# Attention ahead of a mixture of experts on one core: products for pairs of heads in column groups, maxima by single banks, another order on GpSimd, and loads in smaller parts

## The chip, the core and the metric

The kernel runs on one NeuronCore of a Trainium2 chip. Its engines work side by side, each through its own queue in order: TensorE (PE in the profile, its weight loads PEld) multiplies into PSUM, VectorE (DVE), ScalarE (ACT) and GpSimd (POOL) work on elements, SyncE (SP) issues DMAs. They wait for one another by semaphores. The metric is the device time in microseconds of one execution.

## What is computed

A residual layer on x of shape (4, 512, 512) in fp32: attention over a given context, then a mixture of eight experts. The attention's keys and values are the same array; its rows are 4 × 8 heads of 64 features.

```python
def attention(q, k, v, k_length):          # q = layernorm(x), k = v = ctx
    qh, kh, vh = (a.reshape(4, 8, 64, 512) for a in (q, k, v))
    s = SCALE * jnp.log(k_length.astype(jnp.float32))[:, None, None, None]
    attn = jax.nn.softmax(s * jnp.einsum('bhdq,bhdk->bhqk', qh, kh), axis=-1)
    return jnp.einsum('bhqk,bhdk->bhdq', attn, vh).reshape(4, 512, 512)

x = x + attention(_layernorm(x), ctx, ctx, lengths)
x = x + ffn(_layernorm(x), ...)             # top 2 of 8 experts by a sigmoid gate, and one shared
```

## The kernel before

**Tiles.** x has 2048 rows of 512. Sixteen tiles of 128 rows are sixteen pairs of heads: pair `i` holds the heads (i, 0) and (i, 1), counted from 0, so that the third head is (1, 0). Queries run along the 512 columns, keys too, in four chunks (`KC` = 4).

**One head, `p` of pair `i`.** fp32 values are split into a rounded part (`_hi`, type fp32r, one pass of TensorE) and a remainder (`_lo`). ScalarE rounds the key (`k_hl`, L414), the normalized query (`q_hi`, L420) and the key once more (`k_h1`, L422); GpSimd subtracts to get the remainders (`k_hl` L347, `q_f` L351, `q_lo` L355) and computes 1/sigma of the norm (`rstd`; two heads at once in `pair_sigma`, L317). TensorE first multiplies 128 queries by 512 keys four times for the greatest score of each query (`max_scores`, L672: two products into the two banks of `ps_max`, then one reduction by VectorE over both, `take_max` L555, then two more). `spread_row` (L685) turns the negated maxima into a row, which ScalarE copies into the query's remainder (`max_row`, L424), so that the scores come out with the maximum subtracted. `scores_high` (L696) and `scores_low` (L703) give the scores into the four banks of `ps_s`, ScalarE the exponents (`probs`, L435). `weigh_values` (L714) multiplies them in fp32 by a stationary matrix of 128 columns, 64 of values and 64 of ones, so that `ps_o[p]` holds the weighted values in 64 rows and the sums of the exponents in the other 64. An fp32 product of 512 columns is two MATMULs in the trace, an fp32r product one.

**A pair's end.** ScalarE copies the values out (`numerators`, L438), VectorE transposes the sums (`turn_sums`, L560), takes reciprocals of one column of each block, spreads them and multiplies (`normalize`, L568). GpSimd adds the result to x (`add_attention`, L362); VectorE's statistics, GpSimd's `tile_sigma` (L368) and ScalarE's `tile_norm` (L446) give the second norm, which is stored and, by blocks, transposed for the experts.

**Order.** It is written out by hand for each engine, as one `step(i, p)` a head, most of them in a loop over two pairs. TensorE in step (i, p): high scores of the next head, half the maxima of head (i + 1, p), low scores of the next head, the first product with the values of (i, p), the other maxima, three more products, the row. GpSimd in `pair(i)`: `queries(i+1, 1)`, `add_attention(i-1)`, `queries(i+2, 0)` with `pair_sigma(i+2)` at its head, `tile_sigma(i-1)`. ScalarE in a step: numerators, exponents, key, query and key again (`highs`, L409), the row, then a norm or a copy. VectorE: sums, maxima, statistics, maxima, and the rest; from the third pair on ScalarE and VectorE also split one of eleven pieces of the shared expert's weights a step. SyncE loads the rows of a pair once the previous heads' keys and queries are done (`load`, L226); x for the additions comes in two parts of 2 MB (`load_x1`, L263), the shared weights in one go after pair 3.

**Behind attention** `experts_block` begins: two last tiles of `x_hat` are turned on TensorE, the gate's logits are computed (four products in four column groups of 32, L1608), and the shared expert's groups start, then the routed ones. From there TensorE is busy to the end.

## Time and profile before

| | us |
|---|---|
| median of 3 runs (lowest, highest) | 674.04 (673.68, 674.24) |
| the profiled execution | 674.57 |
| its span | 672.8 |
| busy: TensorE / VectorE / ScalarE / GpSimd | 637.6 / 549.5 / 396.7 / 298.2 |
| products with the values, `ps_o` L725, 256 MATMULs | 120.3 |
| maxima, `qmax` L557, 64 reductions | 78.3 |

A row of the timeline names when an instruction began, how long it took, its engine, line and tiles, how many like it stand in a row, and in brackets how long its engine had been idle and what released it. The groups by line give the busy time, the mean ns of one and the idle time before them. The chain of waits is the work that ended last, each step followed back to what released it.

### The profile page before, as it was taken

The page shows a single profiled execution, that of the slowest core. Times are in us where ns is not written, and L with a number is a line of the kernel's source. Part 1 is how long each engine was busy: PE and PEld are TensorE (multiplying, and loading weights), DVE is VectorE, ACT ScalarE, POOL GpSimd, SP SyncE. Part 2 cuts the span into 40 slices and gives each one's busy share as a digit, 9 for nine tenths or more (in the row PEclk, how much of TensorE's full clock was granted, in tenths as well). Part 3 has the DMA queues.
Part 4 walks back from the last instruction along what each step waited for, and adds up shares of the span by engine and source line. Part 5 has one row for each costly group of instructions (what it writes and reads, how often), then busy time and mean ns, then how long its engine had stood idle before and what let it go on. Part 6 is the DMA issues. An engine that isn't in the chain of part 4 may idle for free.

```text
span 672.8 us, 13131 instructions
## 1 busy us (share of the span) xinstructions
PE 637.6 (95%) x3676; PEld 525.7 (78%) x3676; DVE 549.5 (82%) x902; ACT 396.7 (59%) x596; POOL 298.2 (44%) x394
## 2 busy tenths in 40 slices
PE   2799988999999998999999999999999999999997
PEld 1466556556666656998989999999999999999996
DVE  5367888898788785696798899899899899895897
ACT  4567788887878874323545655655655655664220
POOL 5357777777777732004144334535434434312000
PEclk9999999999999998999999999999999999999999
DMA  6467443434444411034789999999999999973892
GB/s 207 137 198 214 139 126 119 134 120 130 122 137 124 133 47 48 1 130 150 211 257 299 308 287 287 306 294 282 302 291 290 298 301 285 291 232 100 300 371 95
DMA packets 88543, 136.29 MB, mean 203 GB/s; under 512 B 10840, under 2 KB 48728, under 8 KB 88512
## 3 DMA queue, kind: packets, MB, share of 16 engines
q1 hardware_dynamic: 81152, 111.79, 54.3%
q0 software_dynamic: 7360, 24.12, 10.7%
q8 instruction: 15, 0.25, 0.2%
q14 instruction: 16, 0.13, 0.1%
HBM read 99.70 MB, written 20.97 MB: 179 GB/s over the span
## 4 chain that ended last, share of the span: by engine, by line
PE 57%; DVE 5%; issue 2%; ACT 1%; POOL 0%; DVEq 0%; ACTq 0%; POOLq 0%
PE ps_h L1573 12%; PE ps_h L1574 12%; PE ps_h L1575 12%; PE ps_y L1593 6%; PE ps_y L1594 6%; PE ps_y L1595 6%; PE ps_o L725 1%; DVE x L1439 1%; PE ps_r L1618 1%; DVE g_f L1253 1%; DVE x L1284 1%; PE ps_r L1651 1%; DVE x_lo L1240 0%; DVE g_lo L1262 0%; PE ps_s L701 0%
## 5 line engine op out<-in xcount | busy, mean ns | idle before, releaser
L1573 PE MATMUL ps_h<-x_hi,w_hi 128*128 128x256 f32 x744 | 210.4, 283 | 0.5 <-DVE g_f L1253 0.4
L1574 PE MATMUL ps_h<-x_lo,w_hi 128*128 128x256 f32 x744 | 209.9, 282 | 0.0
L1575 PE MATMUL ps_h<-x_hi,w_lo 128*128 128x256 f32 x744 | 209.1, 281 | 0.0
L1573 PEld LDWEIGHTS ps_h<-x_hi,w_hi 128*128 128x128 f32 x744 | 134.1, 180 | 4.8 <-issue 3.1
L1574 PEld LDWEIGHTS ps_h<-x_lo,w_hi 128*128 128x128 f32 x744 | 133.8, 180 | 1.3
L1575 PEld LDWEIGHTS ps_h<-x_hi,w_lo 128*128 128x128 f32 x744 | 134.7, 181 | 0.0
L725 PE MATMUL ps_o<-probs,v_t 128*128 128x512 f32 x256 | 120.3, 594 | 0.0
L557 DVE TENSOR_REDUCE qmax<-ps_max 128x2 fp32r<-128x1024 f32 x64 | 78.3, 1224 | 38.2 <-PE ps_max L681 36.3
L1053 POOL DMA_INDIRECT ys<-y_sb,slots_out x46 | 53.1, 1155 | 89.3 <-ACT y_sb L1164 74.4
L725 PEld LDWEIGHTS ps_o<-probs,v_t 128*128 128x128 f32 x256 | 48.8, 191 | 36.2 <-issue 31.9
L86 DVE TENSOR_TENSOR w_lo<-w_f,w_hi 128x1408 fp32r<-128x1408 f32 x48 | 75.7, 1618 | 1.3 <-ACT w_hi L75 1.3
L681 PE MATMUL ps_max<-k_hl,q_hi 128*128 128x512 f32 x128 | 52.4, 492 | 25.4 <-ACT q_lo L426 12.3
L1593 PE MATMUL ps_y<-w_hi,g_hi 128*128 128x512 f32 x186 | 74.7, 402 | 1.0 <-DVE g_lo L1262 0.9
L435 ACT ACTIVATE probs<-ps_s,s_pair 128x1024 f32<-128x1024 f32 x64 | 67.7, 1108 | 10.5 <-PE ps_s L709 6.2
L1594 PE MATMUL ps_y<-w_lo,g_hi 128*128 128x512 f32 x186 | 73.2, 394 | 0.0
L1595 PE MATMUL ps_y<-w_hi,g_lo 128*128 128x512 f32 x186 | 73.0, 393 | 0.0
L75 ACT ACTIVATE w_hi<-w_f 128x1408 fp32r<-128x1408 f32 x48 | 65.2, 1376 | 4.3 <-DMA w_f<-in_L_ffn_w_dram 3.8
L1164 ACT ACTIVATE y_sb<-ps_y 128x512 f32<-128x512 f32 x46 | 27.5, 599 | 67.7 <-PE ps_y L1595 67.7
L1123 ACT ACTIVATE x_hi<-xt 128x512 fp32r<-128x512 f32 x60 | 37.1, 633 | 49.8 <-DVE xt L50 49.8
L1043 POOL DMA_INDIRECT x_rows<-xn,slots_in x46 | 50.2, 1091 | 26.5 <-POOL slots_in L1039 19.5
L681 PEld LDWEIGHTS ps_max<-k_hl,q_hi 128*128 128x128 f32 x128 | 23.8, 198 | 45.9 <-issue 30.7
L1262 DVE TENSOR_TENSOR g_lo<-g_f,g_hi 128x256 fp32r<-128x256 f32 (+1 forms) x93 | 39.4, 424 | 11.2 <-ACT g_hi L1131 8.7
(164 smaller groups left out, 1117.1 us busy)
## 6 DMA issues: line engine op xcount, KB each, us to landing
w_f<-in_L_ffn_w_dram SPq DMA_DIRECT2D x46, 704.0 KB, 4.7
w_f<-in_L_ffn_w_dram SPq DMA_DIRECT2D x23, 512.0 KB
xt<-x_rows SPq DMA_DIRECT2D x176, 64.0 KB, 5.7
xd<-in_x_dram SPq DMA_DIRECT2D x64, 128.0 KB, 2.6
kd<-in_ctx_dram SPq DMA_DIRECT2D x64, 128.0 KB, 2.6
w_f<-in_L_ffn_w_dram SPq DMA_DIRECT2D x23, 192.0 KB
k_rows<-in_ctx_dram SPq DMA_DIRECT2D x64, 64.0 KB, 2.0
x<-in_x_dram SPq DMA_DIRECT2D x2, 2048.0 KB, 10.6
```

Source lines behind the costliest of these rows:

```text
L75: nc.scalar.activation(hi[:, :, :], f[:, :, :], ACT.Copy).then_inc(made, 1)
L86: eng.tensor_tensor(lo[:, :, :], f[:, :, :], hi[:, :, :].bitcast(F32), ALU.subtract).then_inc(made, 1)
L435: nc.scalar.activation(probs[p][:, c, :], ps_s[:, c, :], ACT.Exp, scale=s_pair[:, bass.ts(i, 1)]).then_inc(exp_done, 1)
L557: nc.vector.tensor_reduce(qmax[p][:, 2 * half:2 * half + 2], ps_max[:, :, :], AX.X, ALU.max).then_inc(max_taken, 1)
L681: last = nc.tensor.matmul(ps_max[:, j, :], q_hi[p][:, bass.ts(2 * half + j, P)], k_hl[p][:, :], start=True, stop=True)
L725: last = nc.tensor.matmul(ps_o[p][:, :], v_t[b][:, c, p:p + 2, :], probs[p][:, c, :], start=c == 0, stop=c == KC - 1)
L1573: nc.tensor.matmul(acc, hi[:, c, cols], x_hi[b][:, c, :], start=c == 0, stop=False)
L1574: nc.tensor.matmul(acc, hi[:, c, cols], x_lo[b][:, c, :], start=False, stop=False)
L1575: last = nc.tensor.matmul(acc, lo[:, c, cols], x_hi[b][:, c, :], start=False, stop=c == KC - 1)
L1593: nc.tensor.matmul(ps_y[j][:, :], g_hi[0:r, m, tokens], hi[0:r, m, :], start=m == 0, stop=False)
L1594: nc.tensor.matmul(ps_y[j][:, :], g_hi[0:r, m, tokens], lo[0:r, m, :], start=False, stop=False)
L1595: last = nc.tensor.matmul(ps_y[j][:, :], g_lo[0:r, m, tokens], hi[0:r, m, :], start=False, stop=m == MH - 1)
```

## The change

- `weigh_values` takes both heads of a pair together. The stationary matrix is 64 columns of values; head 0 writes rows 0 to 63 of the one bank `ps_o`, head 1 rows 64 to 127. The ones have left `v_t`.
- `sum_up` computes the sums apart, into `ps_d`: four products with 32 columns of ones, one for each head and each of two chunks, in the four groups of 32 rows, twice a pair. `turn_sums` transposes them once a pair, `add_halves` adds the two parts by a product with `half_sum`, `invert` takes the reciprocals from PSUM.
- A pair's products stand half a pair later: chunks 0 and 1 in step (i, 1), 2 and 3 in step (i + 1, 0). Four `probs` buffers are needed; two of them lie in `xt` and `x_rows`, which are free until later. Additions and second norms move by up to a pair, and three last tiles are left for TensorE in place of two.
- `take_max` reduces one bank; `max_scores` fills the two banks in turn. The row now goes to bank 1.
- ScalarE rounds the key before the exponents. GpSimd computes `pair_sigma` before `queries(i + 2, 0)` and the addition after it.
- x for the additions is loaded in eight parts of 512 KB, the first behind the loads of pair 1, the others and the three weights between later pairs.

```diff
@@ SyncE @@
-        load_x1(slice(0, NT // 2))
         load(1, 1)
-
+        load_x1(1)
+        load_x1(0)
...
         load(2, 0)
-        load_x1(slice(NT // 2, NT))
+        load_x1(2)
         load(3, 1)
-        for n, w in enumerate((dram["sw1"], dram["sw3"], dram["sw2"])):
-            load_part(sp, weights, n, w, w_landed[n])
...
+        load_weight(0)
+        load(4, 0)
+        load_x1(3)
+        load_weight(1)
...
@@ VectorE, one step @@
-            if within(i, p, -1):
-                turn_sums(*((i - 1, 1) if p == 0 else (i, 0)))
             if within(i, p, 2):
                 take_max(i + 1, p, 0)
+            if p and within(i, p, -3):
+                turn_sums(i - 1)
...
             if within(i, p, 2):
-                take_max(i + 1, p, 1)
-            if p == 0 and within(i, p, -1):
+                for c in range(1, KC):
+                    take_max(i + 1, p, c)
+            if p and within(i, p, -3):
+                invert(i - 1)
                 normalize(i - 1)
...
@@ ScalarE, one step @@
+            prepared = (i + 1, 1) if p == 0 else (i + 2, 0)
+            if within(i, p, 3):
+                keys_high(*prepared)
             if within(i, p, 1):
-                exponents(*((i, 1) if p == 0 else (i + 1, 0)))
+                exponents(*((i, 1, b) if p == 0 else (i + 1, 0, 1 - b)))
             if within(i, p, 3):
-                highs(*((i + 1, 1) if p == 0 else (i + 2, 0)))
+                queries_high(*prepared)
...
@@ TensorE @@
+        def weigh_values(i, b, c):
+
+            if c == 0:
+                pe.wait_ge(v_made, i + 1)
+                if not isinstance(i, int) or i >= 1:
+                    pe.wait_ge(numer_made, i)
+            if c % 2 == 0:
+                pe.wait_ge(exp_done, 4 * i + 3 + c // 2)
+            for p in range(2):
+                nc.tensor.matmul(ps_o[head_rows[p], :], v_t[b][:, c, p, :], probs[b][p][:, c, :], start=c == 0,
+                                 stop=c == KC - 1)
...
+            pe.wait_ge(sums_turned, i + 1)
+            nc.tensor.matmul(ps_d[:, 0:L // 32], half_sum[:, :], sums_t[:, 0:L:32], start=True,
+                             stop=True).then_inc(sums_added, 1)
...
+        def sum_up(i, b, half):
+
+            if half == 0:
+                if not isinstance(i, int) or i >= 1:
+                    pe.wait_ge(recip_made, 2 * i - 1)
...
+            for p in range(2):
+                for j in range(2):
+                    at = (2 * p + j) * 32
+                    last = nc.tensor.matmul(ps_d[at:at + 32, :], ones_f[:, 0:32], probs[b][p][:, 2 * half + j, :],
+                                            start=half == 0, stop=half == 1)
```

What this makes of the instructions is shown at three places. The first is TensorE in the middle of attention, one step: `ps_s` are the scores, `ps_max` the maxima (the row where `qmax` is read), `ps_o` and `ps_d` the products with the exponents. Before:

```order
L701 MATMUL ps_s<-q_hi,k_hl 128x512 x4
L681 MATMUL ps_max<-k_hl,q_hi 128x512 x2
L709 MATMUL ps_s<-q_lo,k_h 128x512 x4
L725 MATMUL ps_o<-probs,v_t 128x512
L681 MATMUL ps_max<-k_hl,q_hi 128x512 x2
L725 MATMUL ps_o<-probs,v_t 128x512 x3
L689 MATMUL ps_max<-neg_ident,qmax 1x128 x4
```

and now, in a step of a second head:

```order
L715 MATMUL ps_max<-k_hl,q_hi 128x512
L734 MATMUL ps_s<-q_hi,k_hl 128x512 x4
L715 MATMUL ps_max<-k_hl,q_hi 128x512
L742 MATMUL ps_s<-q_lo,k_h 128x512 x4
L715 MATMUL ps_max<-k_hl,q_hi 128x512 x2
L762 MATMUL ps_d<-sums_t,half_sum 128x16
L756 MATMUL ps_o<-probs,v_t 64x512 x4
L775 MATMUL ps_d<-probs,ones_f 32x512 x4
L722 MATMUL ps_max<-neg_ident,qmax 1x128 x4
```

The first maximum has moved ahead of the scores, all products with the exponents stand behind the last maximum, and they are eight narrow ones and a small one where four wide ones were.

The second is GpSimd in `pair(1)`, from the query's remainder of head (2, 1) to that of head (3, 0). Before:

```order
L355 TENSOR_TENSOR q_lo<-q_f,q_hi 64x512
L364 TENSOR_TENSOR x<-x,attn 128x512
L321 TENSOR_SCALAR var_e<-mv 128x1
L324 TENSOR_TENSOR rstd<-var_e,minus_half 128x2
L328 TENSOR_SCALAR rstd<-mv,rstd 128x2
L332 COPY rstd<-rstd 64x2
L333 COPY rstd<-rstd 64x2
L347 TENSOR_TENSOR k_hl<-kd,k_hl 64x512
L351 TENSOR_SCALAR q_f<-xd,rstd 64x512
L355 TENSOR_TENSOR q_lo<-q_f,q_hi 64x512
```

and now:

```order
L371 TENSOR_TENSOR q_lo<-q_f,q_hi 64x512
L339 TENSOR_SCALAR var_e<-mv 128x1
L342 TENSOR_TENSOR rstd<-var_e,minus_half 128x2
L346 TENSOR_SCALAR rstd<-mv,rstd 128x2
L350 COPY rstd<-rstd 64x2
L351 COPY rstd<-rstd 64x2
L363 TENSOR_TENSOR k_hl<-kd,k_hl 64x512
L367 TENSOR_SCALAR q_f<-xd,rstd 64x512
L371 TENSOR_TENSOR q_lo<-q_f,q_hi 64x512
L380 TENSOR_TENSOR x<-x,attn 128x512
```

The same ten instructions; the addition (`x<-x,attn`) has moved from the second place to the last.

The third is TensorE at the end of attention; behind the branch stands the experts' part. Before:

```order
L701 MATMUL ps_s<-q_hi,k_hl 128x512 x4
L709 MATMUL ps_s<-q_lo,k_h 128x512 x4
L725 MATMUL ps_o<-probs,v_t 128x512 x8
L1553 UNCONDITIONAL_BRANCH
L1608 MATMUL ps_l<-xt,gate_t 32x512 x8
```

and now:

```order
L762 MATMUL ps_d<-sums_t,half_sum 128x16
L756 MATMUL ps_o<-probs,v_t 64x512 x4
L775 MATMUL ps_d<-probs,ones_f 32x512 x4
L756 MATMUL ps_o<-probs,v_t 64x512 x4
L775 MATMUL ps_d<-probs,ones_f 32x512 x4
L1625 UNCONDITIONAL_BRANCH
L1698 MATMUL ps_h<-ident,x_hat 128x128 x4
L1680 MATMUL ps_l<-xt,gate_t 32x512 x4
L762 MATMUL ps_d<-sums_t,half_sum 128x16
L1680 MATMUL ps_l<-xt,gate_t 32x512 x4
```

A tile of `x_hat` is turned before the first logits, and the last addition of the sums' halves stands between the logits.

## Rows read from the trace of the kernel before

**Rows 1.** Table by stages: window, its length, PE, PEld, DVE, ACT, POOL, clock.

```profile
202.00:236.00 34.00, 31.99 (x112) 20.68 (x112) 27.63 (x39) 28.30 (x40) 25.44 (x37) 1.00 0.40 126
...
252.00:269.00 17.00, 15.22 (x98) 10.12 (x97) 10.22 (x45) 7.54 (x14) 4.25 (x15) 0.83 0.14 50
```

**Rows 2.** Chain of waits, one step of TensorE: start, length, what.

```profile
237.31 1.12 PE ps_s L701 x4
...
238.89 0.94 PE ps_s L709 x4
239.83 0.86 PE ps_o L725 x2
...
241.16 2.57 PE ps_o L725 x6
243.73 0.24 PE ps_max L689 x4
```

**Rows 3.** Timeline of TensorE: start, length, instruction, idle before it.

```profile
160.33 0.70 PE L681 MATMUL ps_max<-k_hl,q_hi 128*128 128x512 f32 x2 [0.69 <-ACT q_lo L426]
```

**Rows 4.** Timeline of ScalarE in the same pair.

```profile
158.24 0.82 ACT L420 ACTIVATE q_hi<-xd,rstd 128x512 fp32r<-128x512 f32 x1 [1.50 <-POOL rstd L333]
...
163.65 0.63 ACT L414 ACTIVATE k_hl<-kd 128x512 fp32r<-128x512 f32 x1
```

**Rows 5.** Timeline of GpSimd, from 136 to 165 us.

```profile
136.92 1.50 POOL L351 TENSOR_SCALAR q_f<-xd,rstd 64x512 f32<-64x512 f32 x1 [0.21 <-POOL k_hl L347]
...
150.22 1.27 POOL L347 TENSOR_TENSOR k_hl<-kd,k_hl 64x512 fp32r<-64x512 f32 x1 [0.56 <-ACT k_hl L414]
...
159.88 0.76 POOL L351 TENSOR_SCALAR q_f<-xd,rstd 64x512 f32<-64x512 f32 x1 [0.21 <-POOL k_hl L347]
...
163.49 0.26 POOL L314 TENSOR_SCALAR rstd<-mv,rstd 128x1 f32<-128x1 f32 x1 [0.21 <-POOL rstd L311]
164.43 1.27 POOL L347 TENSOR_TENSOR k_hl<-kd,k_hl 64x512 fp32r<-64x512 f32 x1 [0.68 <-ACT k_hl L414]
```

**Rows 6.** Timeline of VectorE beside the first of them.

```profile
137.18 0.68 DVE L652 TENSOR_TENSOR w_lo<-w_f,w_hi 128x512 fp32r<-128x512 f32 x1
```

**Rows 7.** Timeline of TensorE at attention's end, with the tiled logits.

```profile
245.86 7.03 PE L725 MATMUL ps_o<-probs,v_t 128*128 128x512 f32 x16
252.82 1.92 PE L1608 MATMUL ps_l<-xt,gate_t 128*32 128x512 f32 x16
254.68 0.39 PE L1573 MATMUL ps_h<-x_hi,w_hi 128*128 128x256 f32 x1
254.90 0.28 PE L1574 MATMUL ps_h<-x_lo,w_hi 128*128 128x256 f32 x1
255.02 0.28 PE L1575 MATMUL ps_h<-x_hi,w_lo 128*128 128x256 f32 x1
```

**Rows 8.** Groups by line, VectorE, 150 to 235 us: busy, mean ns.

```profile
L557 DVE TENSOR_REDUCE qmax<-ps_max 128x2 fp32r<-128x1024 f32 x25 | 30.6, 1224 | 13.5 <-PE ps_max L681 12.9
...
L540 DVE BATCH_NORM_STATS2 stats<-x 128x6 f32 x5 | 3.4, 683 | 0.0
```

**Rows 9.** Timeline of all engines near the start.

```profile
17.25 1.05 PE L681 MATMUL ps_max<-k_hl,q_hi 128*128 128x512 f32 x2
...
20.69 0.69 DVE L530 BATCH_NORM_STATS2 stats<-xd 128x6 f32<-128x512 f32 x1 [4.36 <-DMA xd<-in_x_dram]
...
22.95 1.19 PE L681 MATMUL ps_max<-k_hl,q_hi 128*128 128x512 f32 x2 [2.94 <-DVE qmax L557]
...
34.88 1.27 PE L701 MATMUL ps_s<-q_hi,k_hl 128*128 128x512 f32 x4
```

**Rows 10.** Timeline of SyncE's queue near the start.

```profile
8.85 0.41 SPq L265 DMA_DIRECT2D x<-in_x_dram  x1
11.33 1.11 SPq L238 DMA_DIRECT2D xd<-in_x_dram  x2
```

**Rows 11.** Chain of waits behind attention.

```profile
254.04 0.27 DVE recip_col L571
```

More of the change, by code:

```diff
@@ L728, in weigh_values, with step @@
                 last.then_inc(pv_done, 1)
-        def step(i, p, b, turns):
+        def step(i, p, b):
             following = (i, 1) if p == 0 else (i + 1, 0)
+            weighed = (i, b) if p else (i - 1, 1 - b)
+            some = p or not isinstance(i, int) or i >= 1
+            if within(i, p, 2):
+                max_scores(i + 1, p, 0)
             if within(i, p, 1):
@@ L735, in step @@
             if within(i, p, 2):
-                max_scores(i + 1, p, 0)
+                max_scores(i + 1, p, 1)
             if within(i, p, 1):
                 scores_low(*following)
-            weigh_values(i, p, b, [0])
             if within(i, p, 2):
-                max_scores(i + 1, p, 1)
-            weigh_values(i, p, b, [1, 2, 3])
+                max_scores(i + 1, p, 2)
+                max_scores(i + 1, p, 3)
+            if p and within(i, p, -3):
+                add_halves(i - 1)
+            if some:
+                weigh_values(*weighed, 2 * (1 - p))
+                weigh_values(*weighed, 2 * (1 - p) + 1)
+                sum_up(*weighed, 1 - p)
             if within(i, p, 2):
@@ L748, in _ @@
         max_scores(0, 0, 0)
+        max_scores(0, 0, 1)
         pe.wait_ge(gate_landed, 16)
         for c in range(KC):
-            last = nc.tensor.transpose(ps_o[1][:, c * E:(c + 1) * E], gate_sb[:, c:L:KC], ident[0:E, 0:E])
+            last = nc.tensor.transpose(ps_d[:, c * E:(c + 1) * E], gate_sb[:, c:L:KC], ident[0:E, 0:E])
         last.then_inc(gate_turned, 1)
-        max_scores(0, 0, 1)
+        max_scores(0, 0, 2)
+        max_scores(0, 0, 3)
         spread_row(0, 0)
+        max_scores(0, 1, 0)
         scores_high(0, 0)
-        max_scores(0, 1, 0)
+        max_scores(0, 1, 1)
         scores_low(0, 0)
-        max_scores(0, 1, 1)
+        max_scores(0, 1, 2)
+        max_scores(0, 1, 3)
         spread_row(0, 1)
         for i in range(4):
-            step(i, 0, i % 2, i // 2)
-            step(i, 1, i % 2, i // 2)
+            step(i, 0, i % 2)
+            step(i, 1, i % 2)
         with pe.Fori(0, (NT - 6) // 2) as k:
             for b in range(2):
-                step(k * 2 + (4 + b), 0, b, k + 2)
-                step(k * 2 + (4 + b), 1, b, k + 2)
+                step(k * 2 + (4 + b), 0, b)
+                step(k * 2 + (4 + b), 1, b)
         for i in range(NT - 2, NT):
-            step(i, 0, i % 2, i // 2)
-            step(i, 1, i % 2, i // 2)
+            step(i, 0, i % 2)
+            step(i, 1, i % 2)
+        for c in range(2, KC):
+            weigh_values(NT - 1, 1, c)
+        sum_up(NT - 1, 1, 1)
+        keep["pe"] = {"add_halves": add_halves}
     keep["heads"] = NH
     keep["done"] = {"row": row_made, "k_low": klo_made, "q_low": qlo_made, "weighed": pv_done, "numer": numer_made,
-                    "sums": sums_turned, "x_hat": xhat_made, "xt": xt_made, "xn": xhat_stored, "xn_last": last_stored, "pad": pad_stored,
+                    "recip": recip_made, "x_hat": xhat_made, "xt": xt_made, "xn": xhat_stored, "xn_last": last_stored, "pad": pad_stored,
                     "high": whi_made, "low": wlo_made}
@@ L1622, in turn_tile @@
         def turn_tile(n, b):
-            pe.wait_ge(first["x_hat"], NT - 1 + n)
+            pe.wait_ge(first["x_hat"], NT - 2 + n)
             for c in range(KC):
-                last = nc.tensor.transpose(ps_y[n][:, bass.ts(c, P)], x_hat[b][:, c:L:KC], ident[:, :])
+                last = nc.tensor.transpose(turned_at[n][:, bass.ts(c, P)], x_hat[b][:, c:L:KC], ident[:, :])
             last.then_inc(S["tile_turned"], 1)
@@ L1658, in _ @@
         pe.wait_ge(first["row"], NH)
+        turn_tile(0, 2)
         logits(0)
+        keep["pe"]["add_halves"](NT - 1)
         logits(1)
         up(-NA, -NA % 2, [0])
-        pe.wait_ge(first["numer"], NH)
-        pe.wait_ge(first["sums"], NH)
-        turn_tile(0, 2)
+        pe.wait_ge(first["numer"], NT)
+        pe.wait_ge(first["recip"], 2 * NT - 1)
+        turn_tile(1, 1)
         logits(2)
-        turn_tile(1, 0)
+        turn_tile(2, 0)
         turn_logits(0)
```

283 lines of the change are left out of this document (149 added, 134 removed).

## The prediction

> **What bounds the kernel now.** I read the table by stages first, since the change touches only the attention stage (the first 253 us) and the few us behind it. In a settled stretch of that stage [rows 1] TensorE is busy 94% of the time, ScalarE 83%, VectorE 81%, GpSimd 75%. From about 255 us to the end TensorE works almost without a break on the experts, whose code is not touched, so what attention saves or loses reaches the end as it is. The question is what sets the period of a pair of heads.
>
> The chain of waits at 237 us gives TensorE's own work for one head, without a stall [rows 2]: 1.12 for the high scores, 0.46 for half of the maxima (238.43 to 238.89), 0.94 for the low scores, 0.86 for the first product with the values, 0.47 for the other half of the maxima (240.69 to 241.16), 2.57 for three more products, 0.24 for the row: 6.66 us, or 13.3 for a pair. But a pair takes 14.2 us: GpSimd's key remainder for the second head of a pair begins at 150.22 and again at 164.43 [rows 5]. The rest is one wait per pair: at 160.33 the maxima wait 0.69 us for ScalarE's row [rows 3]. ScalarE was late because its rounding of q had waited 1.50 us for GpSimd's `rstd` [rows 4]. So the pair runs in a loop through GpSimd: key remainder, queries, addition, `rstd`, then q, row, exponents and the next key on ScalarE. GpSimd's timeline says how full it is [rows 5]: from 150.22 to the end of its last instruction for the pair (163.49 + 0.26 = 163.75) it waits for nothing but itself, 13.53 us; it then idles 0.68 us until ScalarE's next key (ScalarE begins that key at 163.65 [rows 4]). The 75% hide this, because between its instructions GpSimd waits for its own last result. It is therefore the second bound, only 0.2 to 0.7 us behind the present period.
>
> **The sum, part by part.** Times are against the profiled execution, 674.57 us (span 672.8); the median of the runs, 674.04, is 0.5 less.
>
> *Products with the values and the sums.* Before, eight 128-column products a pair, 0.86 us each: 3.43 a head [rows 2]. Now each step has four products of 64 columns in two column groups (two rounds) and four of 32 columns in four groups (one round). The nearest row is the gate's logits, four products in four column groups: eight of them take 252.82 to 254.68, 1.86 us, where eight untiled ones take 245.86 to 252.82, 6.96 us [rows 7]. So a round of four costs 0.93 with entry and exit, and 0.86 inside. Leaving the groups costs more: the first full-width product after them holds TensorE 0.22 us where the next takes 0.12 (254.90 to 255.02) [rows 7]. I take 3 × 0.93 + 0.2 for the extra changes of group width = 3.0. The bounds: 2.6 if the changes cost nothing, 4.3 if 64-column groups do not overlap (4 × 0.86 + 0.86), 6.9 if none do. I take the value by the logits, since they have the same 512 columns and type.
> The Trainium skill, TensorE: Matmul & The Clock Gate, Measured speedup vs the span model, speaks against this much: three products of 32 columns side by side ran only 2.38 times as fast as one after another. As an estimate from that page, three rounds of 0.86 at 2.38/3 of full overlap would be 3.2, a pair on TensorE 13.2 in place of 12.7. The logits' rows show more overlap (6.96/1.86, 3.7 times for four), so I stay with them; the rule is part of why B below is not rarer.
> *The rest of TensorE's step* stays: 1.12 + 0.94 + 4 × 0.235 + 0.24 = 3.24, plus half of the small product that adds the halves (0.1): 6.35 a step, 12.7 a pair against 13.3. The stall of 0.7 is gone too if the row comes in time: now the first maximum needs no row, and 1.36 us of work (0.24 + 1.12) stands before the second, and the row's copy is one short instruction of ScalarE.
> *One-bank maxima on VectorE.* Eight reductions a pair of 512 values in place of four of 1024. A reduction of 1024 takes 1.224 us, a pass over 512 by bn_stats 0.683 [rows 8]; I take 0.69 each, 5.5 against 4.9 us, bounds 0.61 and 0.75. One of the two transposes of the sums goes, about as long as one pass over 512. So VectorE keeps its load, 27.63 of 34 us [rows 1], 11.6 us a pair; the maxima of the two banks now overlap TensorE. New is that `invert` stands behind the four maxima, and `sum_up` waits for it in the same step; behind `sum_up` on TensorE are the row and the next pair's scores. TensorE reaches it some 5.5 us into the step, VectorE some 5.0: no cost, but slack of only 0.5.
> *ScalarE* loses one of its two copies of the products a pair and rounds k before the exponents, which start one instruction later; by my count of the step, the next scores, which wait for them, have some 1 us to spare. Behind the key on ScalarE stand the exponents, q and the row.
> *GpSimd* executes exactly the same instructions, with `rstd` for the next pair ahead of the addition. That removes ScalarE's 1.50 wait, but none of the 13.53 us. With its loop's branch and wait, of which the 0.68 gap bounds the cost, the floor is 13.8 to 14.2. It moves with `q_f`: 0.76 us at 159.88, but 1.50 at 136.92 [rows 5], where VectorE works at a multiplication and then at a weight remainder, of 0.68 us at 137.18 [rows 6]. So a pair goes from 14.2 to about 13.9 in the settled part and to some 14.2 where VectorE also makes weight remainders: 7.0 a step. Behind GpSimd's key remainder waits TensorE with the maxima; behind its `q_lo` the low scores and, on SyncE, the loads for the next pair.
> *The middle:* from 34.88 [rows 9] to 243.97 (243.73 + 0.24 [rows 2]) are 29 steps, 7.21 each. Now the first six, where GpSimd has no or fewer additions and norms to do, at 6.75 (6.35 and two handovers with VectorE); the other 23 at 7.0: 201.5 against 209.1, **−7.6 us**. Bounds −13 (all at GpSimd's 13.7, the first at 6.35) and 0.
>
> *The start.* The 2 MB piece of x is issued at 8.85, ahead of the third head's x at 11.33 [rows 10]. VectorE then stands 4.36 us for that x at 20.69; TensorE had had the second head's maxima ready at 18.30 (17.25 + 1.05), and waits for VectorE until 22.95 [rows 9]. With x1 behind `load(1, 1)` and in 512 KB parts, the third head's x lands in time: about 3.3 us. One-bank maxima let VectorE begin while TensorE still multiplies, about 0.6 us a head for two heads. **−4.5 us**, bounds −6 and −2.5. The other x and weight parts have several pairs' time and hide as now.
>
> *The tail.* The weighing now lags half a pair. After the last row TensorE has 2.06 for scores, three groups of products (3 × 3.0) and a small one: 11.3 against 8.85 (243.97 to 252.82): +2.5 less some 0.3, since the exponents are long done: **+2.2**. Then the sums: before, the reciprocal follows the transpose at once, at 254.04 [rows 11]; now a product adds the halves first, behind a turned tile and logits on TensorE: **+1.1** in the chain that ends at the last `x_hat`. A third tile is turned in that wait.
> Sum: 674.57 − 7.6 − 4.5 + 2.2 + 1.1 = 665.8; by the median 665.2. I forecast **665**.
>
> **Rivals.**
> *A, GpSimd runs easier than the rows say* (chance 0.12): `q_f` falls outside VectorE's multiplications, 13.75 a pair, TensorE 6.35 in the first steps (−4 more), and the clock, 0.83 in the stretch behind attention [rows 1], stays high (−3): 657. For it: both are seen at 0.76. Against: VectorE is over 80% busy.
> *B, handovers keep the period* (0.15): TensorE's fourth maximum waits for VectorE, which is late from its transposes, and three changes of width take 0.3 each. Steps stay at 7.2, only the start and the tail count: 674 − 4.5 + 3.3 = 673. For it: the period is now made by a loop, not by an engine.
> *C, slower, by the chain max → invert → sum_up* (0.10): `ps_d` is one bank, so the sums of this pair wait until VectorE, after four maxima, has inverted those of the last. If `invert` ends 0.5 us later in the step than I have it, TensorE stalls, and everything behind it, ScalarE's row included, moves. The start and the tail leave 1.2 us of gain, so from 7.26 a step the kernel is slower than before, and from 7.3 measurably; at 7.5: 29 × 0.29 = +8.4 − 4.5 + 3.3: 681. For it: slack of 0.5 us; weight remainders of 0.68 [rows 6] stand in the same queue.
> *D, columns do not overlap* (0.02): 64-column groups one after another, products at 6.9, a step of 10.1: 674 + 29 × 2.9 − 1.2 = 757. Against it are the logits' rows.
>
> **How the numbers follow.** The forecast (0.61) holds 660 to 670; A reaches down to 655, B from 670 to 675, C upward of 676. 655 to 676 takes in the bounds of the middle and the start; it leaves out D, most of C and the edge of A. A measurement tells some 0.2% (1.3 us) from no change. Faster by more: the forecast, A and half of B, 0.81; within it: 0.05, from B; slower: C, D and the edge of B, 0.14.
>
> **What would show it.** In the profile after: rounds of 64-column products every 0.86 us with two starts together; TensorE's own step 6.2 to 6.5; GpSimd's key remainders 13.8 to 14.1 apart every second time, with almost no wait for ScalarE, and TensorE's wait moved to `klo` (L347's successor); no wait for `rstd` on ScalarE; the third head's statistics before 17 us; attention's last product about 9 us earlier than 252.8, and the last `x_hat` about 8 earlier than 260. I am wrong if TensorE's waits are for VectorE's maxima or reciprocal (B, C), or if GpSimd's period is below 13.7.

## The result, and the profile after

The changed kernel takes 670.57 us (median of 12 runs, 669.77 to 671.99), the kernel before 674.25 us beside it: ratio 0.9951, 95% interval 0.9938 to 0.9965. I had forecast 665. The direction holds; the gain is 3.3 us by the ratio, where the forecast had 9.

The profiled execution has a span of 668.3 us (before 672.8). Three marks cut it: the high scores of the third head and of the last, and the end.

| stretch | before | after | difference | forecast |
|---|---|---|---|---|
| to the third head's scores | 34.88 | 31.96 | −2.9 | −4.5 |
| 29 steps to the last head's scores | 208.9 | 204.5 | −4.4 | −7.6 |
| from there to the end | 429.0 | 431.8 | +2.8 | +3.3 |

*The middle.* The table by stages, after; the first row's counterpart of before stands further down, the others answer to [rows 1] (window, its length, PE, PEld, DVE, ACT, POOL, clock):

```profile
17.00:34.00 17.00, 10.62 (x33) 7.57 (x32) 6.91 (x12) 10.16 (x13) 8.46 (x11) 0.74 0.57 170
...
202.00:236.00 34.00, 31.27 (x162) 17.97 (x162) 29.51 (x46) 24.68 (x34) 23.63 (x33) 1.00 0.38 117
252.00:269.00 17.00, 15.89 (x121) 13.31 (x120) 8.55 (x62) 6.42 (x12) 3.06 (x12) 0.90 0.05 18
```

TensorE is now 92% busy from 202 to 236 us, where it was 94%. Its step, after, in the timeline of TensorE (start, length, instruction), where nothing holds it up, shows the column groups:

```profile
36.17 0.64 PE L756 MATMUL ps_o<-xt,v_t 128*64 128x512 f32 x1
36.17 0.64 PE L756 MATMUL ps_o<-x_rows,v_t 128*64 128x512 f32 x1
36.65 0.59 PE L756 MATMUL ps_o<-xt,v_t 128*64 128x512 f32 x1
...
38.03 0.62 PE L775 MATMUL ps_d<-xt,ones_f 128*32 128x512 f32 x2
...
39.03 0.40 PE L722 MATMUL ps_max<-neg_ident,qmax 128*1 128x128 f32 x4
```

Both groups start at 36.17, and the next pieces follow every 0.43 to 0.48 us. Products and sums take 2.86 us (36.17 to 39.03), where I had 3.0. The steps (from one head's high scores to the next) between 45.90 and 64.55 last 6.2 to 6.3 us, where I had 6.35.

GpSimd, after, one pair (timeline; answers to [rows 5]):

```profile
168.93 1.28 POOL L380 TENSOR_TENSOR x<-x,attn 128x512 f32 x1 [0.28 <-issue]
...
171.69 0.26 POOL L332 TENSOR_SCALAR rstd<-mv,rstd 128x1 f32<-128x1 f32 x1 [0.21 <-POOL rstd L329]
172.51 1.27 POOL L363 TENSOR_TENSOR k_hl<-kd,k_hl 64x512 fp32r<-64x512 f32 x1 [0.56 <-POOL rstd L332]
...
178.90 1.29 POOL L363 TENSOR_TENSOR k_hl<-kd,k_hl 64x512 fp32r<-64x512 f32 x1 [0.17 <-POOL rstd L351]
180.40 0.98 POOL L367 TENSOR_SCALAR q_f<-xd,rstd 64x512 f32<-64x512 f32 x1 [0.21 <-POOL k_hl L363]
...
183.09 1.28 POOL L380 TENSOR_TENSOR x<-x,attn 128x512 f32 x1 [0.28 <-issue]
```

From addition to addition a settled pair takes 14.16 us. The 0.68 us of waiting for ScalarE's key is gone, and yet GpSimd idles 0.56 us ahead of the pair's first key remainder, now behind nothing but its own `rstd` of the tile's norm (L332). Between the additions at 66.20 and 154.78 us, where the weights' remainders are made, six pairs take 14.76 us each. VectorE, from 202 to 236 us, is busy 29.51 us where it was 27.63 [rows 1], so its load did not stay as I had it. Who waits for it is in the list of waits of 60 to 225 us (total us, times, longest):

```profile
ACT k_hl L436 <- PE ps_s L742: 28.1, 20, 2.0
...
PE ps_max L715 <- POOL k_hl L363: 14.1, 13, 1.4
```

TensorE waits for GpSimd's key remainder, ScalarE for TensorE. TensorE's wait for the row [rows 3] is not in the list, and ScalarE waits for the pair's `rstd` [rows 4] once, for 0.5 us.

*The start*, after, rows of all engines (answers to [rows 9]):

```profile
15.07 0.65 DVE L558 BATCH_NORM_STATS2 stats<-xd 128x6 f32<-128x512 f32 x1
...
22.17 1.26 POOL L363 TENSOR_TENSOR k_hl<-kd,k_hl 64x512 fp32r<-64x512 f32 x1 [4.11 <-ACT k_hl L436]
...
23.48 0.79 PE L715 MATMUL ps_max<-k_hl,q_hi 128*128 128x512 f32 x1 [2.81 <-POOL k_hl L363]
...
24.08 1.91 PE L734 MATMUL ps_s<-q_hi,k_hl 128*128 128x512 f32 x4
...
31.96 1.91 PE L734 MATMUL ps_s<-q_hi,k_hl 128*128 128x512 f32 x4
```

The third head's statistics come at 15.07, where they stood until 20.69. But now a product of the next head's maxima stands ahead of the second head's scores on TensorE, and it waits 2.81 us for a key remainder, which waits 4.11 us for ScalarE. At 24.08 and 31.96 the four scores take 1.91 us; from 24 to 26 and from 32 to 34 us the granted clock is 0.50, the level of 1.2 GHz, and TensorE had stood idle 2.81 and 1.33 us shortly before. Before, at 34.88, the scores took 1.27 [rows 9]. The granted clock of 17 to 34 us is 0.74 after and 1.00 in the same window before (last column but two):

```profile
17.00:34.00 17.00, 12.74 (x33) 8.10 (x32) 6.44 (x8) 9.80 (x12) 6.67 (x10) 1.00 0.46 133
```

*The tail*, after (TensorE, VectorE, ScalarE; answers to [rows 7, 11]), and the last `x_hat` of before:

```profile
247.46 1.06 PE L775 MATMUL ps_d<-probs,ones_f 128*32 128x512 f32 x8
...
250.12 0.40 PE L762 MATMUL ps_d<-sums_t,half_sum 128*128 128x16 f32 x2
...
250.56 0.26 DVE L600 RECIPROCAL recip_col<-ps_d 128x16 f32<-128x16 f32 x1 [1.25 <-PE ps_d L762]
...
256.29 0.81 ACT L477 ACTIVATE x_hat<-x,rstd 128x512 f32<-128x512 f32 x1 [0.61 <-POOL rstd L332]
```
```profile
259.98 0.81 ACT L453 ACTIVATE x_hat<-x,rstd 128x512 f32<-128x512 f32 x1 [0.55 <-POOL rstd L314]
```

Attention's last product ends at 248.52, 4.3 us earlier than before, while the last head's scores began 7.3 earlier. The last `x_hat` comes 3.7 us earlier, where I had about 8, and the end 4.5.

### The profile page after: what moved, and what is told of

Read it like the earlier page. It is cut to its first block, busy times and chain, and to the rows that moved or that the text cites. A ratio compares the mean times of both kernels' runs of the same rounds, so it can differ in the third digit from the quotient of the medians.

```text
span 668.3 us, 13606 instructions
## 1 busy us (share of the span) xinstructions
PE 625.9 (94%) x3968; PEld 499.2 (75%) x3968; DVE 551.2 (82%) x949; ACT 386.0 (58%) x580; POOL 290.8 (44%) x394
## 4 chain that ended last, share of the span: by engine, by line
PE 56%; DVE 5%; issue 2%; DMA 1%; ACT 1%; POOL 1%; POOLq 0%; ACTq 0%; DVEq 0%
PE ps_h L1645 11%; PE ps_h L1646 11%; PE ps_h L1647 11%; PE ps_y L1665 6%; PE ps_y L1666 6%; PE ps_y L1667 6%; DVE x L1509 1%; PE ps_o L756 1%; DVE g_f L1323 1%; DMA xt<-ys 1%; PE ps_d L775 1%; DVE x L1354 1%; PE ps_r L1723 1%; PE ps_r L1690 1%; DVE g_lo L1332 0%
## 5 line engine op out<-in xcount | busy, mean ns | idle before, releaser
L1647 PE MATMUL ps_h<-x_hi,w_lo 128*128 128x256 f32 x744 | 208.9, 281 | 0.0
L586 DVE TENSOR_REDUCE qmax<-ps_max 128x1 fp32r<-128x512 f32 x128 | 84.4, 681 | 31.9 <-PE ps_max L715 30.4
L715 PE MATMUL ps_max<-k_hl,q_hi 128*128 128x512 f32 x128 | 54.2, 454 | 31.3 <-POOL k_hl L363 27.1
L715 PEld LDWEIGHTS ps_max<-k_hl,q_hi 128*128 128x128 f32 x128 | 25.3, 199 | 43.4 <-issue 29.7
L363 POOL TENSOR_TENSOR k_hl<-kd,k_hl 64x512 fp32r<-64x512 f32 x32 | 42.0, 1313 | 17.3 <-ACT k_hl L436 8.5
L436 ACT ACTIVATE k_hl<-kd 128x512 fp32r<-128x512 f32 x32 | 20.2, 630 | 48.4 <-PE ps_s L742 41.5
L50 DVE STREAM_TRANSPOSE xt<-xt 128x512 f32<-128x512 f32 x44 | 47.3, 1130 | 0.0
```

The costliest lines, as they stand in the source:

```text
L586: nc.vector.tensor_reduce(qmax[p][:, c:c + 1], ps_max[:, c % 2, :], AX.X, ALU.max).then_inc(max_taken, 1)
L715: nc.tensor.matmul(ps_max[:, c % 2, :], q_hi[p][:, bass.ts(c, P)], k_hl[p][:, :], start=True, stop=True).then_inc(max_ready, 1)
L1647: last = nc.tensor.matmul(acc, lo[:, c, cols], x_hi[b][:, c, :], start=False, stop=c == KC - 1)
```

## The experiments

Times are medians; a ratio is to the kernel before, run beside it. "A pair" is the distance of two additions on GpSimd in settled pairs, behind 155 us.

**Has TensorE slack?** (`max_scores`)

```
+            if c % 2 == 0:
+                nc.tensor.matmul(ps_max[:, c % 2, :], q_hi[p][:, bass.ts(c, P)], k_hl[p][:, :], start=True, stop=True)
             nc.tensor.matmul(ps_max[:, c % 2, :], ...).then_inc(max_ready, 1)
```

> The changed kernel with the first and the third product of each head's maxima issued twice (the same bank, the same result): TensorE gets 2 x 0.235 = 0.47 us more per head, 0.94 per pair, some 28 us over the kernel if nothing hides it. Theory (GpSimd's own chain of instructions, 14.15 us a pair, sets the period; TensorE's own work is 12.5 a pair): TensorE's wait for GpSimd's key remainder shrinks by what is added, the settled period stays 14.15, and only the first pairs and the last, some 6 steps, lengthen: 670.6 + 1 to 4 = 672 to 675. Rival (the period is a sum of handovers with TensorE in the loop): each step is longer by 0.47 and the time is 690 or more.

673.22 us, ratio 1.0001 (0.9986 to 1.0015), so about 3.4 us over the changed kernel. GpSimd in this kernel:

```profile
172.20 1.28 POOL L380 TENSOR_TENSOR x<-x,attn 128x512 f32 x1 [0.28 <-issue]
...
186.36 1.29 POOL L380 TENSOR_TENSOR x<-x,attn 128x512 f32 x1 [0.28 <-issue]
```

Still 14.16 us a pair, with 0.94 us of work more on TensorE in each. The 28 us of the expectation is a slip: 64 more products of 0.235 us are 15 us. So some 12 of 15 us are hidden, and the rival would have come to 685. The settled pairs do not depend on TensorE's work; GpSimd's chain, which stands still only behind its own results there, is their bound. The first steps do depend on it: the six from the third head's scores on take 40.96 us, 39.52 in the changed kernel.

**What is the 0.56 us?** First GpSimd's loop written out, in the changed kernel and in the one before:

```
-        with pool.Fori(2, NT - 2) as i:
+        for i in range(2, NT - 2):
             pair(i, i * 2 + 2)
```

> The changed kernel with GpSimd's loop over the pairs written out (the same instructions in the same order, no branch, waits on constants). Theory (the 0.56 us that GpSimd idles ahead of each pair's first key remainder is its loop's branch, and it lies in the chain that sets the period): a settled pair goes from 14.15 to 13.6, one beside weight remainders from 14.7 to 14.15; 22 x 0.55 = 12 us, less what TensorE (12.5) and its handovers then hold: 658 to 662. Rival (the idle time is a wait for another engine that the profile does not name, or comes back as time to fetch the longer code): 669 to 672.

> The kernel before with the same loop of GpSimd written out. There the idle time ahead of the pair's key remainder was 0.68 us and ended with ScalarE's key, which began 0.78 us ahead of it. Theory (before the change a loop through ScalarE sets 14.2 to 14.25 a pair and the branch is hidden behind it): 0 to 0.2 us a pair, 669 to 673. Rival (GpSimd's chain with its branch already set the period before, so only the branch kept the two kernels together): 13.7 a pair, 22 x 0.5 = 11 us less: 662.

Then only one wait moved back to where the kernel before has it, behind the branch:

```
             if within(i, 0, 3):
+                if not isinstance(i, int) or i >= 3:
+                    pool.wait_ge(rstd2_made, i - 2)
+                    pool.sem_inc(pool_passed, 1)
                 queries(i + 1, 1, calls)
...
                 tile_sigma(i - 2, calls)
-                pool.wait_ge(rstd2_made, i - 1)
-                pool.sem_inc(pool_passed, 1)
+                if isinstance(i, int) and i > NT - 2:
+                    pool.wait_ge(rstd2_made, i - 1)
+                    pool.sem_inc(pool_passed, 1)
...
+        pair(2, 6)
-        with pool.Fori(2, NT - 2) as i:
+        with pool.Fori(3, NT - 2) as i:
```

> The changed kernel with one wait of GpSimd moved: that for the last result of a tile's norm (rstd2), which the change put at the end of a pair, ahead of the loop's branch, stands behind the branch again, at the start of the next pair (the first pass of the loop is written out for it). Theory (0.2 to 0.3 us of the 0.56 us of idle time ahead of the pair's first key remainder is this wait, which no longer overlaps the branch; in the kernel before with both orders, where it stands behind, 0.33 us is left): 13.9 us a pair, 22 x 0.25 = 5.5 us less: 665 to 667. Rival (the idle time is the branch alone, 0.56 wherever the wait stands): 14.15 a pair, 670 to 671.

Written out, after: 663.78 us, ratio 0.9849 (0.9833 to 0.9865), a little above the 658 to 662 expected. Written out, before: 670.79, 0.9968 (0.9951 to 0.9985). Wait moved: 667.45, 0.9910 (0.9887 to 0.9933). GpSimd with the wait moved:

```profile
166.07 1.28 POOL L380 TENSOR_TENSOR x<-x,attn 128x512 f32 x1 [0.29 <-issue]
...
169.36 1.28 POOL L363 TENSOR_TENSOR k_hl<-kd,k_hl 64x512 fp32r<-64x512 f32 x1 [0.33 <-POOL rstd L332]
...
179.97 1.29 POOL L380 TENSOR_TENSOR x<-x,attn 128x512 f32 x1 [0.29 <-issue]
```

and with the loop written out:

```profile
165.47 1.29 POOL L380 TENSOR_TENSOR x<-x,attn 128x512 f32<-128x512 f32 x1 [0.17 <-issue]
...
168.69 1.29 POOL L363 TENSOR_TENSOR k_hl<-kd,k_hl 64x512 fp32r<-64x512 f32 x1 [0.25 <-POOL rstd L332]
...
179.01 1.27 POOL L380 TENSOR_TENSOR x<-x,attn 128x512 f32<-128x512 f32 x1 [0.17 <-issue]
```

The idle time is 0.56, 0.33 and 0.25 us; a pair takes 14.16, 13.90 and 13.54. So 0.23 of the 0.56 is the wait's place: I read it so that, ahead of the branch, GpSimd takes the branch only when its norm has come back, and that behind it the two overlap. Without the branch the idle time is only 0.08 shorter (0.33 to 0.25); the other gain of the written-out loop lies in shorter gaps ahead of other instructions (0.17 in place of 0.29 at the addition), whose waits are on constants and whose addresses are fixed. The Trainium skill, Advanced Engine Details and Errata, Control Flow Timing, gives 51 ns for a branch and 108 for one with a comparison; the 0.08 measured lies between them. The moved wait shortens the middle by 4.5 us (200.05 for 204.5), of which 2.8 reach the end by the ratios; from 255 to 300 us the granted clock is 0.93 there and 0.96 in the changed kernel. With the wait behind the branch the six pairs beside weight remainders take 14.25 us each, against 14.76. That is 0.51, twice what the wait gives a settled pair: the twelve `q_f` of these pairs add up to 12.3 us in the changed kernel and to 10.3 with the wait moved, where the last eight take 0.76 or 0.77 each. I take it that the wait's place has also moved them away from VectorE's two-operand work. In the kernel before the written-out loop is worth 0.16 us a pair only (14.24 to 14.08), as expected where the bound is not GpSimd alone.

**What the orders are worth.** Three edits of the kernel before, none of which touches products, maxima or loads: `rstd` of the next pair ahead of the addition; k rounded ahead of the exponents; both.

```
             else:
-                if p == 0:
-                    pair_sigma(i, calls)
                 pool.wait_ge(rstd_made, 2 * i + 2)
...
+            if within(i, 0, 4):
+                pair_sigma(i + 2, calls)
+                pool.wait_ge(rstd_made, 2 * i + 6)
+                pool.sem_inc(pool_passed, 1)
...
                 add_attention(i - 1)
```

> The kernel before, with only rstd of the next pair made ahead of the addition on GpSimd (with one wait of about 0.1 us for its own copies). Theory (GpSimd's chain already sets the period before, and its 0.68 us of idle time per pair is mostly the loop's branch, which no order removes): ScalarE's wait of 1.5 us for rstd goes, the period stays 14.2: 672.5 to 674.5. Rival (what I had predicted: the loop through rstd costs 0.3 us a pair that the order gives back): 23 pairs x 0.3 = 7 us less: 667.

```
             if within(i, p, 3):
+                keys_high(*prepared)
             if within(i, p, 1):
                 exponents(...)
             if within(i, p, 3):
-                highs(...)
+                queries_high(*prepared)
```

> The kernel before with only ScalarE's new order: k rounded ahead of the exponents. Of the two orders together the kernel gains 3.6 us, by rstd first alone it loses 5. Theory (in the kernel before, GpSimd idles 0.68 us for that key; with the key in time 0.33 is left, but ScalarE's q still waits for rstd, and the maxima for the row): 14.25 to 14.0 a pair or so, 22 x 0.2 = 4 us: 669 to 671. Rival (the loop through rstd, q and row holds the period by itself): 673 to 675, no change.

> The kernel before with both orders of the change and nothing else of it: rstd ahead of the addition on GpSimd, and ScalarE's rounding of k ahead of the exponents (products with the values, maxima and loads as before). Theory (the two orders belong together; rstd first alone cost 5 us since GpSimd then waited 1.3 us for the key): GpSimd runs through, 14.15 to 14.3 a pair with its extra wait of 0.1; TensorE's 13.3 fits below. So as before or a little better: 671 to 674. Rival (without the shorter products the handovers of TensorE keep GpSimd waiting): 675 or more.

`rstd` first alone: 677.29 us, ratio 1.0078 (1.0054 to 1.0102), slower. The key first alone: 670.91, 0.9977 (0.9956 to 0.9999), a small gain; GpSimd's idle time ahead of the pair's key remainder falls from 0.68 to 0.33 us, but one `q_f` a pair now takes 1.27 in place of 0.98, and a settled pair takes 14.15 for 14.24. Both: 669.98, 0.9940 (0.9918 to 0.9962), as much as the whole change gives, and below the 671 to 674 expected. GpSimd with `rstd` first alone:

```profile
157.96 1.28 POOL L362 TENSOR_TENSOR x<-x,attn 128x512 f32 x1 [0.29 <-POOL rstd L333]
...
166.22 1.27 POOL L345 TENSOR_TENSOR k_hl<-kd,k_hl 64x512 fp32r<-64x512 f32 x1 [1.29 <-ACT k_hl L416]
...
172.97 1.27 POOL L362 TENSOR_TENSOR x<-x,attn 128x512 f32 x1 [0.29 <-POOL rstd L333]
```

and with both orders:

```profile
166.27 1.28 POOL L362 TENSOR_TENSOR x<-x,attn 128x512 f32 x1 [0.29 <-POOL rstd L333]
...
173.57 1.28 POOL L345 TENSOR_TENSOR k_hl<-kd,k_hl 64x512 fp32r<-64x512 f32 x1 [0.33 <-POOL rstd L314]
...
180.12 1.28 POOL L362 TENSOR_TENSOR x<-x,attn 128x512 f32 x1 [0.29 <-POOL rstd L333]
```

With the key late, GpSimd idles 1.29 us for it, and a settled pair takes 14.5 to 15.0 us. I had expected no loss, so the theory that its chain alone set the time before falls: there the pair's loop ran through both engines. With both orders a pair takes 13.85, less than the changed kernel's 14.16: the wait is behind the branch there, and both `q_f` take 0.76. And TensorE is at its end: from 168.5 to 196.9 us it is busy 27.90 of 28.40. The next run has the same with GpSimd's loop written out, and the one after it the changed kernel with the key late:

> The kernel before with both orders and with GpSimd's loop written out. The changed kernel with the loop written out took 13.52 a pair and 663.8 us. Theory (with the chain of GpSimd shortened, what the column-tiled products freed on TensorE begins to count: here TensorE's own work is 13.33 a pair, of which 98% was busy at 13.85): 13.6 to 13.8 a pair, 668 to 670, that is 4 to 6 us behind the changed kernel with the same loop. Rival (the products bring nothing even then, GpSimd's chain being the bound in both): 13.5 a pair, 664 to 666.

> The changed kernel with one part undone: ScalarE rounds the next k behind the exponents again, not ahead of them. Theory now (that order is what lets GpSimd run through without a wait for ScalarE; with rstd ahead of the addition and the key still late, the kernel before went from 14.25 to 14.55 a pair and in the part with weight remainders from 14.8 to 15.3): GpSimd waits some 1 us a pair for the key, the period is 14.5 to 14.7, 25 x 0.4 = +10 us: 678 to 683. Rival (GpSimd's chain alone is the bound whatever ScalarE's order): 670 to 672.

Orders with the loop written out: 668.45 us, 0.9941 (0.9920 to 0.9962), still 13.87 a pair (additions at 164.30 and 178.17). TensorE, busy 33.25 of the 34 us from 168 to 202, sets it, and not GpSimd. The changed kernel with its shorter products goes to 13.54 there; it also differs in the maxima and the loads, which no run separates. The key late in the changed kernel: 672.66, 0.9989 (0.9974 to 1.0005), a pair of 14.25. Its price is 2.5 us, not the 10 I had expected: I take it that TensorE's slack brings ScalarE the scores earlier, so that less hangs on the order; no run separates that.

**The weights' remainders.** VectorE writes zeros where it subtracted; the experts compute without those low parts.

```
-            nc.vector.tensor_tensor(weights["lo"]..., weights["f"]..., hi.bitcast(F32), ALU.subtract)
+            nc.vector.memset(weights["lo"]....bitcast(F32), 0.0)
```

> The changed kernel with the remainders of the shared expert's weights left out: where VectorE subtracted, it now only writes zeros into the same place, at the same point of its queue (so the experts compute without the low parts of those weights). Theory (between 66 and 155 us a pair takes 14.5 to 15.2 us in place of 14.15 because GpSimd's instructions run slower beside VectorE's two-operand subtractions in SBUF: its q_f takes 1.1 to 1.3 us there and 0.76 or 0.97 elsewhere): the period there falls to 14.15 to 14.3, some 6 pairs x 0.5 = 3 us: 667 to 668. Rival (those pairs are longer since VectorE's queue is longer by an instruction, whatever it does): a memset takes a part of the subtraction's time only, 669 to 670.5.

667.50 us, ratio 0.9913 (0.9893 to 0.9934). Six pairs from 66 us on take 14.26 us in place of 14.76. GpSimd and VectorE in the changed kernel:

```profile
106.97 1.33 POOL L367 TENSOR_SCALAR q_f<-xd,rstd 64x512 f32<-64x512 f32 x1 [0.21 <-POOL k_hl L363]
```
```profile
105.66 1.64 DVE L613 TENSOR_TENSOR attn<-numer,recip 128x512 f32<-128x512 f32 x1
107.23 0.51 DVE L684 TENSOR_TENSOR w_lo<-w_f,w_hi 128x352 fp32r<-128x352 f32 x1
```

and GpSimd without the remainders:

```profile
106.40 0.97 POOL L367 TENSOR_SCALAR q_f<-xd,rstd 64x512 f32<-64x512 f32 x1 [0.21 <-POOL k_hl L363]
```

Beside the remainder behind the multiplication this `q_f` of GpSimd takes 0.36 us more (1.33 for 0.97).

**The start.** The load alone in the kernel before (`load(1, 1)` ahead of the first 2 MB of x), and in the changed kernel the next head's first maxima behind the scores, for the first pair:

```
+            early = isinstance(i, int) and i == 0
-            if within(i, p, 2):
+            if within(i, p, 2) and not early:
                 max_scores(i + 1, p, 0)
             if within(i, p, 1):
                 scores_high(*following)
+            if within(i, p, 2) and early:
+                max_scores(i + 1, p, 0)
```

> The kernel before, with only the first 2 MB piece of x issued behind the loads of the second pair. Theory (the start term by itself): the third head's statistics no longer stand 4.36 us for their x; the start gives what I forecast for the queue alone, 3.3 us, of 674.2: 671. If that cannot be had because the exponents, TensorE's slower clock or GpSimd hold the start anyway, as the changed kernel's start suggests (2.9 us in all, with the one-bank maxima in it): 672 to 673.5.

> The changed kernel with, in the first pair only, the first product of the next head's maxima behind the high scores on TensorE instead of ahead of them. Theory (the start gave 2.9 us and not 4.5, since that product stands ahead of the scores and waits for GpSimd's key remainder, which waits for ScalarE): TensorE's 2.8 us of idle time before 23.5 us goes, of which the first scores come some 1 to 2 us earlier: 669 to 669.5. Rival (the exponents with their table load, the slower clock of TensorE there and the maxima hold the start anyway): 670 to 671.

The load: 671.97 us, 0.9975 (0.9962 to 0.9989). The order: 668.58, 0.9927 (0.9908 to 0.9947). TensorE with the load alone, the scores of the second and the third head:

```profile
22.44 2.09 PE L705 MATMUL ps_s<-q_hi,k_hl 128*128 128x512 f32 x4
...
32.24 1.27 PE L705 MATMUL ps_s<-q_hi,k_hl 128*128 128x512 f32 x4
```

The third head comes 2.6 us earlier (32.24 for 34.88), so nearly all of the changed kernel's 2.9 is the load's. With the order the second head's scores come at 21.77, not 24.08, and the third's at 29.47, not 31.96; of 2.5 us won there 1.2 arrive at the fourth head (38.39 for 39.62).

**What comes next.** The addition on VectorE; `q_f` on ScalarE; both edits that helped; and those with one `q_f` on ScalarE.

> The changed kernel with the addition of the attention to x taken from GpSimd and done on VectorE right behind the multiplication that makes it (one instruction of 128 x 512 a pair, valid result). Theory (GpSimd sets the period): GpSimd loses 1.2 us of a 14.15 us chain, so the period falls to 13.0 by GpSimd; VectorE, 29.5 of 34 us busy, gains some 0.69 and comes to 13.0 a pair of pure work too, so I expect 13.2 to 13.5, 22 pairs x 0.8 = some 17 us: 650 to 657. Rival (VectorE with its handovers is already the bound, since the maxima stand behind its other work): the period stays 14.1 or grows by the 0.69: 670 to 686.

> The changed kernel with the full-precision q of a head (q_f, the operand of its remainder) made by ScalarE right behind its rounded q, in place of GpSimd (valid result). Theory (GpSimd's own chain sets the period): it loses two instructions of 0.76 to 1.3 us with their 0.2 us of waiting for its own result, some 2.1 us of 14.15 a pair; ScalarE gains 1.3 and comes to 12.3, VectorE has 12.3, TensorE 12.5. Moving the addition took only 0.5 us of a pair (VectorE was full then), here no engine is over 12.5, so 13.2 to 13.5 a pair with handovers: 22 x 0.8 = some 17 us: 651 to 658. Rival (a second loop, through ScalarE's row and exponents, is as long): the period stays near 14: 666 to 671; more than 672 if ScalarE's longer step holds the row back.

> Both edits that helped so far in the changed kernel: GpSimd's loop written out, and in the first pair the next head's first maxima behind the high scores on TensorE (by itself 1.6 us). They lie in different stretches, so the gains should add: 1.5 us below the run with the written-out loop alone, 656 to 660 if that run is as the theory has it. Rival: the start's gain is taken up by GpSimd, which is the bound from the fifth pair on, whatever the start: equal to the run with the loop alone.

> The changed kernel with GpSimd's loop written out, the first pair's new order, and q_f of a pair's first head (the one that GpSimd makes beside VectorE's multiplication, 0.98 to 1.3 us) made by ScalarE. Theory (GpSimd is still the bound at 13.52 a pair): it loses 1.2 us with its wait, TensorE with its handovers takes over at 12.9 to 13.2: 22 x 0.4 = 9 us less than 661.3: 652 to 656. Rival (as when both q_f were on ScalarE, GpSimd then waits for ScalarE, and the period stays at 13.5): 660 to 662.

The addition on VectorE: 665.37 us, 0.9887 (0.9867 to 0.9907), outside both the expected 650 to 657 and the rival's 670 to 686. VectorE is then busy 32.35 of 34 us and TensorE 32.03; which of the two holds the pair no run separates. `q_f` on ScalarE: 667.29, 0.9914 (0.9892 to 0.9936), in the range of the rival, though a settled pair takes 13.6 us and not 14: GpSimd now waits for ScalarE. The stages of the kernel with the addition on VectorE, and of the waits of 60 to 225 us of the one with `q_f` on ScalarE:

```profile
168.00:202.00 34.00, 32.03 (x165) 17.84 (x166) 32.35 (x52) 26.77 (x38) 23.13 (x36) 1.00 0.45 130
```
```profile
POOL q_lo L369 <- ACT q_f L447: 27.5, 24, 2.2
```

The loop written out with the start's order: 661.27 us, 0.9832 (0.9810 to 0.9854), the fastest here, though above the 656 to 660 expected: 11 us under the kernel before and 8 under the changed one. With one `q_f` on ScalarE besides: 664.04, 0.9862 (0.9838 to 0.9885), worse, and outside both ranges of the expectation: 13.0 to 13.4 us in settled pairs, but up to 16.2 where ScalarE also rounds weights.

## Why the prediction was right or wrong

1. *TensorE's step*: right in size. 2.86 for 3.0, the step 6.2 to 6.3 for 6.35. The estimate from the Trainium skill, TensorE: Matmul & The Clock Gate, Measured speedup vs the span model, was 3.2; the measurement is below both.
2. *The bound moves to GpSimd, TensorE waits for its key remainder, ScalarE's wait for `rstd` goes*: right, and the doubled products show the first for the settled pairs.
3. *The size of GpSimd's floor*: the step that failed. I took 13.53 us of instructions and, for the loop's branch and wait, a term bounded by the 0.68 of [rows 5], of which I let 0.4 stand: 13.9 us, and 14.2 beside weight remainders. Measured: 14.16 and 14.76. The term was 0.56 in every pair. The instructions are the same, but the change also moves a wait, that for the tile's norm, from behind the loop's branch to ahead of it (in GpSimd's `pair`, not among the lines of the diff that I showed), and I did not price that. With this one wait back in its place a settled pair takes 13.90, the number of the forecast. I had also read the 0.68 us as a wait for ScalarE that an order could remove; with the key in time 0.33 of it is left, and 0.25 with the loop written out. Beside weight remainders I added 0.3 to the settled pair. It is 0.60 in the changed kernel (14.76 for 14.16), 0.50 of which goes with the remainders, and the kernel before already took 14.79 from addition to addition there (95.45 to 110.24 us), which I did not read. That the wait's move brings these pairs to 14.25, near my 14.2, is partly luck, since it also moved `q_f`.
4. *The middle*: −4.4 for −7.6. The first six steps took 39.5 us, where I had 40.5, and the other 23 took 165.0, where I had 161.0. With the wait moved these 23 take 161.05: the excess is the wait of point 3.
5. *What carries it*: of the 7.6 us, 2.8 lay in the first six steps, by TensorE's shorter step, and 4.8 in the others, by GpSimd. The middle of the kernel before with only the two orders is 204.85 us (34.12 to 238.97), that of the changed kernel 204.5, but this near-equality is a coincidence of two differences. In the first six steps the orders alone give 0.5 us (42.79 to 42.25) and the changed kernel 3.3 (39.52), so there the shorter products and the new maxima pay, by some 2.7 (the load alone leaves these six at 42.77). In the other 23 the orders alone come to 162.6 and the changed kernel to 165.0, the wait's place costing more than the rest brings (161.05 with the wait moved). In the settled pairs the 0.4 us of TensorE per step is slack; once GpSimd's loop is shorter, the changed kernel is 0.33 a pair ahead.
6. *The start*: −2.9 for −4.5. The load is 2.6 of 3.3. The 1.2 for one-bank maxima did not come: the order that puts a maximum ahead of the scores waits for GpSimd there. The run without it has the third head's scores 5.4 us earlier than before, of which part is lost again by the fourth head. That TensorE ran at the rate of 1.2 GHz in these steps I had not counted; what it costs by itself no run separates.
7. *The tail*: +2.8 for +3.3; of its parts, TensorE's work was +3.0 for +2.2 up to the last sum, and the reciprocal +0.8 for +1.1. Counted from the last head's scores, the last `x_hat` comes 3.6 us later than before; 0.8 us are won again behind it, where the granted clock of 252 to 269 us is 0.90 and was 0.83 [rows 1]. What wins them no run separates, so that the nearness of the sum is in part luck.
8. *Rivals*: The time lies nearer to B's 673 than to my 665, but not by B's mechanism: TensorE's handovers had slack. C did not happen: only the weight loads of the sums wait for the reciprocal (11 times from 60 to 225 us, at most 0.8 us), and no product stands idle for it. A needed 13.75 a pair.

## What to carry to other kernels

Where an engine's chain of waits for its own results is the bound, count its gaps like its instructions: where a wait stands beside a loop's branch, and whether it is on a constant, was worth more in the settled pairs here than a product made shorter on an engine with slack. Before crediting a part of a change, ask what the period would be if only the orders changed, and compare stage by stage: two middles of equal length hid a gain of 2.7 us and a loss of 2.4. An order that removes one wait can cost time alone (`rstd` first: 1.0078) and gain beside another (both: 0.9940); price them together.

## What the runs showed of the hardware

A multiplication of two SBUF operands on VectorE takes 0.69 us when GpSimd is idle, and 1.69 beside it. VectorE, changed kernel:

```profile
179.05 1.69 DVE L613 TENSOR_TENSOR attn<-numer,recip 128x512 f32<-128x512 f32 x1
...
243.87 0.69 DVE L613 TENSOR_TENSOR attn<-numer,recip 128x512 f32<-128x512 f32 x1
```

The first starts at 179.05, during GpSimd's key remainder (178.90 to 180.19), and ends at 180.74, 0.55 us after it; the `q_f` begun at 180.40 ends at 181.38, 0.64 after the multiplication, and takes 0.98 in place of 0.76. They look as if they ran almost one after the other. The Trainium skill, SBUF — State Buffer, SBUF: two separate sides, says so: a VectorE instruction with two SBUF inputs and a GpSimd instruction hold a shared pair of ports for their whole length, and the other blocks. The rows agree.

On GpSimd, a wait for its own last result cost 0.23 us more ahead of the loop's branch than behind it (0.56 and 0.33 us), and writing the loop out took 0.36 us a pair more off (13.90 to 13.54).
